# Merged input transfers, unchecked expert index, and a reordered last layer norm in an attention-free MoE block

## The diff under test

The weights of the keys stand in one array with the transposed input, so one transfer brings the key weights and the first sequence; the value and query weights go first on ScalarE's queue. A copy of b2 for each of the 128 partitions stands behind W2 in one array, so an expert has two transfers in place of three. The expert's index is read by a call that leaves out the run-time assertion of its bounds. At the end the third norm of sequences 5 and 6 is issued by token tile, with the last sequence's roots in between; VectorE takes the second statistics of tile 0 ahead of the first statistics of tile 1, and the epsilon scaling of tile 1 after its scaling. The last sequence's result goes through other buffers (`u_last`, `fin_last`).

```diff
-        xt = sb("xt", [D, B * S])
+        kx = sb("kx", [D, D + B * S])
+        xt, xt_d = kx[:, D:D + B * S], kx_d[:, D:D + B * S]
-        wkvqc = sb("wkvqc", [D, 4 * D])
+        wvqc = sb("wvqc", [D, 3 * D])
+        w_kvq = [kx[:, 0:D], wvqc[:, 0:D], wvqc[:, D:2 * D]]
...
-        w2 = [sb(f"w2_{s}", [128, NF, D]) for s in range(R * TOP_K)]
-        b2 = [sb(f"b2_{s}", [128, D]) for s in range(R * TOP_K)]
+        w2 = [sb(f"w2_{s}", [128, NF + 1, D]) for s in range(R * TOP_K)]
+        b2 = [w2[s][:, NF, :] for s in range(R * TOP_K)]
...
+        u_last, fin_last = y[(B - 1) % 2], u[(B - 1) % 2]
...
-            sp.dma_start(xt[:, 0:S], xt_d[:, 0:S]).then_inc(in_xt[0], 16)
-            sp.dma_start(wkvqc[:, D:3 * D], wkvqc_d[:, D:3 * D]).then_inc(in_vq, 16)
+            sp.dma_start(kx[:, 0:D + S], kx_d[:, 0:D + S]).then_inc(in_xt[0], 16)
...
-                    expert.append(sp.value_load(top_i[b % R][0:1, k:k + 1], min_val=0, max_val=E - 1))
+                    expert.append(nc.values_load(
+                        top_i[b % R][0:1, k:k + 1], engines=(ET.SP,), min_val=0, max_val=E - 1,
+                        skip_runtime_bounds_check_because="the index search over E columns gives 0 to E - 1"))
...
                     sp.dma_start(w2[s][:, :, :].rearrange("p c d -> p (c d)"),
-                                 w2_d[bass.ds(e, 1), :, :].rearrange("e p n -> (e p) n")).then_inc(w2_in[s], 16)
-                    sp.dma_start(b2[s][:, :], b2_d[bass.ds(e, 1), :].partition_broadcast(128)
-                                 .rearrange("p e d -> p (e d)")).then_inc(b2_in[s], 16)
+                                 w2b_d[bass.ds(e, 1), :, :].rearrange("e p n -> (e p) n")).then_inc(w2_in[s], 16)
...
-            act.dma_start(wkvqc[:, 0:D], wkvqc_d[:, 0:D]).then_inc(in_k, 16)
-            act.dma_start(wkvqc[:, 3 * D:4 * D], wkvqc_d[:, 3 * D:4 * D]).then_inc(in_c, 16)
+            act.dma_start(wvqc[:, 0:2 * D], wvqc_d[:, 0:2 * D]).then_inc(in_vq, 16)
+            act.dma_start(wvqc[:, 2 * D:3 * D], wvqc_d[:, 2 * D:3 * D]).then_inc(in_c, 16)
...
+            def norm3_tile(b, t):
+                if t == 0:
+                    act.wait_ge(out_dma[b % 2], 16 * (b // 2))
+                    act.wait_ge(shift_ok[2], b + 1)
+                a = nc.scalar.activation(fin[b % 2][:, t, :], u[b % 2][:, t, :], ACT.Identity,
+                                         bias=shift[2][b % R][:, t:t + 1], scale=rstd[2][b % R][:, t:t + 1])
+                if t == NT - 1:
+                    a.then_inc(fin_ok, 1)
...
             load_sqrt()
-            norm3(5)
+            norm3_tile(5, 0)
             root_last(1, 0)
-            norm3(6)
+            norm3_tile(5, 1)
+            norm3_tile(6, 0)
+            root_last(2, 0)
             root_last(1, 1)
-            root_last(2, 0)
+            norm3_tile(6, 1)
             root_last(2, 1)
...
             scale_last(0)
+            pair_stats_last(2, 0, u_last, u_last_ok[0])
             stats_place_last(1)
-            pair_stats_last(2, 0, u[(B - 1) % 2], u_last_ok[0])
             center_last(1)
-            scale_eps_last(1)
             scale_last(1)
             invert_root_last(2, 0)
-            pair_stats_last(2, 1, u[(B - 1) % 2], u_last_ok[1])
+            scale_eps_last(1)
+            pair_stats_last(2, 1, u_last, u_last_ok[1])
             finish_last(0)
```

More of the change, by code:

```diff
@@ L9 @@
 AX = mybir.AxisListType
+ET = mybir.EngineType
 ATTN_EPS = 1e-6
@@ L13, with attention_free_moe_block @@
 TOP_K = 2
-def attention_free_moe_block(nc, xt_d, x_d, wkvqc_d, w1b_d, w2_d, b2_d, wr_d, rows_d, ident_d, out_d):
+def attention_free_moe_block(nc, kx_d, x_d, wvqc_d, w1b_d, w2b_d, wr_d, rows_d, ident_d, out_d):
     B, S, D = x_d.shape
     E = w1b_d.shape[0]
-    NF = w2_d.shape[2] // D
+    NF = w2b_d.shape[2] // D - 1
     F = NF * D
@@ L139, in attention_free_moe_block @@
         last_out_ps = [out_ps[0][:, 0:D], h_ps[0][0][:, 0:D]]
-        in_k = sem("in_k")
         in_vq = sem("in_vq")
@@ L194, in attention_free_moe_block @@
         w2_in = [sem(f"w2_in{s}") for s in range(R * TOP_K)]
-        b2_in = [sem(f"b2_in{s}") for s in range(R * TOP_K)]
         h_in_ps = [sem(f"h_in_ps{k}") for k in range(TOP_K)]
@@ L266, in store_last @@
                 sp.dma_start(out_d[B - 1, t * 128:(t + 1) * 128, :],
-                             fin[(B - 1) % 2][:, t, :]).then_inc(out_dma[(B - 1) % 2], 16)
+                             fin_last[:, t, :]).then_inc(out_dma[(B - 1) % 2], 16)
             fetch(0)
@@ L295, in project_first @@
                 pe.wait_ge(in_xt[b], 16)
-                pe.wait_ge(in_k if n == 0 else in_vq, 16)
+                pe.wait_ge(in_xt[0] if n == 0 else in_vq, 16)
                 if b == 1 and n == 2:
                     pe.wait_ge(q_tanh_ok, 1)
-                pe.matmul(first_kvq_ps[b][n], wkvqc[:, n * D:(n + 1) * D], xt[:, b * S:(b + 1) * S], start=True,
+                pe.matmul(first_kvq_ps[b][n], w_kvq[n], xt[:, b * S:(b + 1) * S], start=True,
                           stop=True).then_inc(ready, 1)
@@ L306, in project @@
                 pe.wait_ge(in_xt[pieces(GB * g) - 1], 16)
-                pe.matmul(kvq_ps[g % 2][n][:, :], wkvqc[:, n * D:(n + 1) * D], xt[:, g * GS:(g + 1) * GS],
+                pe.matmul(kvq_ps[g % 2][n][:, :], w_kvq[n], xt[:, g * GS:(g + 1) * GS],
                           start=True, stop=True).then_inc(ready, 1)
@@ L775, in halve_wc @@
                 dve.wait_ge(in_c, 16)
-                nc.vector.tensor_scalar(wc_half[:, :], wkvqc[:, 3 * D:4 * D], 0.5, None, ALU.mult).then_inc(wc_ok, 1)
+                nc.vector.tensor_scalar(wc_half[:, :], wvqc[:, 2 * D:3 * D], 0.5, None, ALU.mult).then_inc(wc_ok, 1)
             def add_x(b):
@@ L870, in weigh_b2 @@
                 for k in range(TOP_K):
-                    dve.wait_ge(b2_in[TOP_K * (b % R) + k], 16 * (b // R + 1))
+                    dve.wait_ge(w2_in[TOP_K * (b % R) + k], 16 * (b // R + 1))
                 dve.wait_ge(w_top_ok, b + 1)
@@ L904, in scale_w2_last @@
                 dve.wait_ge(w2_in[s], 16 * (b // R + 1))
-                nc.vector.tensor_scalar(w2[s][:, :, :], w2[s][:, :, :], w_top[b % R][:, k:k + 1], None,
+                nc.vector.tensor_scalar(w2[s][:, 0:NF, :], w2[s][:, 0:NF, :], w_top[b % R][:, k:k + 1], None,
                                         ALU.mult).then_inc(w2_scaled_ok[k], 1)
@@ L967, in scale_last @@
                 dve.wait_ge(last_std_ok[1][t], 1)
-                dve.wait_ge(fin_ok, b - 1)
-                nc.vector.scalar_tensor_tensor(out=u[b % 2][:, t, :], in0=x1_beta[b % R][:, t, :],
+                dve.wait_ge(z_ok, b - 1)
+                nc.vector.scalar_tensor_tensor(out=u_last[:, t, :], in0=x1_beta[b % R][:, t, :],
                                                scalar=last_std[1][t][:, :], in1=z[:, t, :], op0=ALU.mult,
@@ L977, in finish_last @@
                 dve.wait_ge(last_stats_ok[2][t], 1)
-                dve.wait_ge(out_dma[b % 2], 16 * (b // 2))
-                nc.vector.tensor_scalar(fin[b % 2][:, t, :], u[b % 2][:, t, :], last_stats[2][t][:, 0, 1:2],
+                dve.wait_ge(fin_ok, b - 1)
+                nc.vector.tensor_scalar(fin_last[:, t, :], u_last[:, t, :], last_stats[2][t][:, 0, 1:2],
                                         last_rstd[2][t][:, :], ALU.subtract, ALU.mult).then_inc(fin_last_ok[t], 1)
@@ L1365 @@
     arrays = {
-        "xt": X.transpose(2, 0, 1).reshape(D, B * S),
+        "kx": _np.concatenate([_np.asarray(inputs["L0_attn_Wk"]), X.transpose(2, 0, 1).reshape(D, B * S)], axis=1),
         "x": X,
-        "wkvqc": _np.concatenate([_np.asarray(inputs["L0_attn_W" + n]) for n in "kvqc"], axis=1),
+        "wvqc": _np.concatenate([_np.asarray(inputs["L0_attn_W" + n]) for n in "vqc"], axis=1),
         "w1b": _np.concatenate([W1, _np.asarray(inputs["L0_ffn_b1"]).reshape(E, NF, D).transpose(0, 2, 1)], axis=2),
-        "w2": W2.reshape(E, NF, D, D).transpose(0, 2, 1, 3).reshape(E, D, NF * D),
-        "b2": _np.asarray(inputs["L0_ffn_b2"]),
+        "w2b": _np.concatenate([W2.reshape(E, NF, D, D).transpose(0, 2, 1, 3).reshape(E, D, NF * D),
+                                _np.broadcast_to(_np.asarray(inputs["L0_ffn_b2"])[:, None, :], (E, 128, D))], axis=2),
         "wr": _np.asarray(inputs["L0_ffn_Wr"]),
```

## What the kernel has to compute

```python
def _L0_attn_ref(X, Wq, Wk, Wv, Wc):
    V = jnp.einsum('bld,de->ble', X, Wv)
    K = jnp.exp(jnp.einsum('bld,de->ble', X, Wk))
    K_factor = jnp.cumsum(K, axis=1) + EPS
    S = jnp.cumsum(K * V, axis=1) / K_factor
    Q = jax.nn.sigmoid(jnp.einsum('bld,de->ble', X, Wq))
    return jnp.einsum('bld,de->ble', S * Q, Wc)

def _L0_ffn_ref(x, W1, b1, W2, b2, Wr, br, gamma, beta):
    rw = jax.nn.softmax(x.mean(axis=1) @ Wr + br, axis=-1)
    ...
    tk_w, tk_i = jax.lax.top_k(rw_tok, TOP_K)
    tk_w = jax.nn.softmax(tk_w, axis=-1)
    h = jax.nn.gelu(jnp.einsum('nd,edf->enf', x_flat, W1) + b1[:, None, :], approximate=False)
    expert_out = jnp.einsum('enf,efd->end', h, W2) + b2[:, None, :]
    ...
    y = out + x
    return (y - mu) / jnp.sqrt(var + LN_EPS) * gamma + beta

x = _layernorm(x + _L0_attn_ref(x, ...), axis=-1)
x = _layernorm(x + _L0_ffn_ref(x, ...), axis=-1)
```

## Baseline

| what | us |
|---|---|
| median of 3 executions | 88.77 |
| lowest and highest | 88.66, 89.19 |
| the profiled execution | 88.92 |
| its span in the trace | 87.1 |
| TensorE busy | 80.9 (93%) |
| VectorE busy | 71.9 (83%) |
| ScalarE busy | 60.2 (69%) |
| GpSimd busy | 43.6 (50%) |

### Profiler output for the unedited kernel

One profiled execution on the slowest core, in us unless ns is written; L12 is line 12 of the kernel. 1 busy time (PEld: TensorE's weight loads), 2 busy tenths in 40 slices (PEclk: granted clock), 3 DMA queues, 4 the chain that ended last, 5 costly groups with the idle time before them and its releaser, 6 DMA issues.

```text
span 87.1 us, 1986 instructions
## 1 busy us (share of the span) xinstructions
PE 80.9 (93%) x504; PEld 70.5 (81%) x504; DVE 71.9 (83%) x264; ACT 60.2 (69%) x161; POOL 43.6 (50%) x77
## 2 busy tenths in 40 slices
PE   6999998999999999999999999999999999999700
PEld 6976456548998889989999999899899999999600
DVE  1049999999999989999999999996596679289790
ACT  2334078896944796359858708986999994999840
POOL 0006024039325340896570544978658799877400
PEclk9999999999999999999999999999999999999995
DMA  1985990058248707798648717913874886220122
GB/s 29 227 285 153 207 271 5 0 173 297 73 86 215 241 13 147 249 265 245 189 104 196 251 18 197 281 63 63 205 247 105 213 255 190 60 60 8 53 67 60
DMA packets 12780, 13.22 MB, mean 152 GB/s; under 512 B 1248, under 2 KB 8288, under 8 KB 12768
## 3 DMA queue, kind: packets, MB, share of 16 engines
q1 hardware_dynamic: 12480, 12.96, 53.2%
q10 hardware_dynamic: 288, 0.13, 0.5%
HBM read 12.03 MB, written 1.05 MB: 150 GB/s over the span
## 4 chain that ended last, share of the span: by engine, by line
PE 67%; DVE 22%; issue 4%; ACT 1%; POOL 1%; DVEq 0%; POOLq 0%
PE bank L402 28%; PE bank L417 25%; DVE k_inv L753 6%; PE bank L441 4%; PE bank L322 4%; DVE kv_sum L757 3%; DVE k_sum L748 3%; PE bank L347 2%; PE bank L361 2%; DVE stats L788 1%; DVE kv_gate L764 1%; PE bank L299 1%; DVE o_t L771 1%; DVE res L782 1%; POOL rstd L1246 1%
## 5 line engine op out<-in xcount | busy, mean ns | idle before, releaser
L402 PE MATMUL bank<-x_t,w1b 128*128 128x256 f32 x128 | 31.6, 383 | 0.0
L1246 POOL TENSOR_TENSOR rstd<-var_eps,neg_half 128x2 f32<-128x2 f32 x22 | 17.6, 799 | 25.7 <-DVE var_eps L799 25.3
L417 PEld LDWEIGHTS bank<-w,h_t 128*128 128x128 f32 x224 | 26.7, 192 | 0.6
L417 PE MATMUL bank<-w,h_t 128*128 128x128 f32 x224 | 27.1, 276 | 0.0
L598 ACT ACTIVATE h_t<-bank,w1b 128x256 f32<-128x256 f32 x64 | 25.6, 474 | 0.9 <-PE bank L402 0.6
L402 PEld LDWEIGHTS bank<-x_t,w1b 128*128 128x128 f32 x128 | 22.6, 190 | 3.0 <-DMA w1b<-in_w1b 0.8
L753 DVE RECIPROCAL k_inv<-k_sum 128x256 f32<-128x256 f32 x8 | 14.0, 1747 | 0.1
L575 ACT ACTIVATE x<-res,shift,rstd 128x128 f32<-128x128 f32 x16 | 7.0, 486 | 5.8 <-POOL shift L1252 5.8
L1238 POOL TENSOR_TENSOR kv<-k_exp,v_sb 128x256 f32<-128x256 f32 x8 | 5.8, 725 | 6.8 <-ACT v_sb L563 6.1
L748 DVE TENSOR_TENSOR_SCAN k_sum<-ones,k_exp 128x256 f32<-128x256 f32 x8 | 5.4, 676 | 4.5 <-ACT k_exp L558 4.5
L307 PE MATMUL bank<-xt,wkvqc 128*128 128x512 f32 x18 | 8.9, 602 | 0.0
(11 more groups left out here) (77 smaller groups left out, 119.1 us busy)
## 6 DMA issues: line engine op xcount, KB each, us to landing
w1b<-in_w1b SPq DMA_DIRECT2D x16, 258.0 KB, 3.3
w<-in_w SPq DMA_DIRECT2D x16, 256.0 KB, 3.8
b<-in_b SPq DMA_DIRECT2D x16, 64.0 KB, 3.5
x_tok<-in_x SPq DMA_DIRECT2D x1, 896.0 KB, 8.4
out<-fin SPq DMA_DIRECT2D x7, 128.0 KB, 1.8
xt<-in_xt SPq DMA_DIRECT2D x3, 256.0 KB, 4.3
xt<-in_xt SPq DMA_DIRECT2D x2, 128.0 KB, 3.0
rows<-in_rows SPq DMA_DIRECT2D x1, 132.0 KB, 5.9
```

Of the source, the lines that this page charges most:

```text
L402: mm = pe.matmul(h_ps[k][half][:, (c % 2) * S:(c % 2 + 1) * S], w1b[s][:, c * D:(c + 1) * D], x1_t[b % R][:, :], start=True, stop=True)
L417: mm = pe.matmul(out_ps[k][:, t * D:(t + 1) * D], h_t[k][:, c, t * 128:(t + 1) * 128], w2[s][:, c, :], start=(c == 0), stop=(c == NF - 1))
L1246: nc.gpsimd.tensor_tensor(rstd[n][b % R][:, :], var_eps[n][b % R][:, :], neg_half[:, :], ALU.pow).then_inc(rstd_ok[n], 1)
```

## Measured

Run time stayed within half a per cent, down by 0.29%.

| | before | changed |
|---|---|---|
| median of 22 executions | 88.64 us | 88.50 us |
| lowest and highest | 88.21, 89.19 | 88.19, 88.75 |
| profiled execution | 88.92 us | 88.23 us |
| its span | 87.1 us | 86.4 us |

The ratio of the changed kernel to the one before is 0.9971, 95% interval 0.9958 to 0.9984. On 88.64 us that is 0.26 us less (0.14 to 0.37); the medians differ by 0.14 us, the means (88.70 and 88.45 us) by 0.24 us, and the fastest execution is the same to 0.02 us. The two profiled executions differ by 0.69 us, much more than the kernels do, so this pair of traces alone must not be read as the effect of the change.

What follows compares the result with a forecast made beforehand. Input, then VectorE was taken to bound the start, VectorE's chain the middle until 27.85 us, then TensorE, and last-tile steps the end; plus 0.1, 0, minus 0.25 turned 88.77 into 88.6 us, range 88.0 to 89.2.

Steps and rivals of the forecast that it cites:

- The start: Warm-up to first exponential: earlier merged transfer gains nothing, lands 0 to 0.3 us later, most likely 0.1 us visible.
- The middle: Expert fetches lose the assertion and b2 issues, but no fetch stands on the chain of waits: counted 0.
- The end: Last tile: 0.33 us of tile 0 statistics off, 0.14 us epsilon scaling moved; 0.25 of 0.47 us kept as gain.
- the 0.22 us that the forecast allowed for waits: Last tile: the part of 0.47 us of VectorE work not counted as gain, because waits replace it.
- The rival: Start: merged transfer lands well after 4.1 us, TensorE idles, projections stretch, 0.7 us lost: 89.2 us; no own chance given.

## Afterwards

### Why the prediction was right in the time and wrong in two of its terms

The forecast was 88.6 us, a change within 1%, from plus 0.1 us at the start, nothing in the middle and minus 0.25 us at the end, 0.15 us less in sum. Measured was a ratio of 0.9971 (0.9958 to 0.9984), 88.64 to 88.50 us in the median, 0.26 us less by the ratio.

**The main cause** of those 0.26 us: the inputs of the first key projection land 0.1 to 0.3 us earlier, because none of them comes over ScalarE's DMA queue any more. Of that 0.16 us reach the first exponential, and the reordered end gives another 0.09 us. Two traces with equally fast first matmuls show it, the changed kernel's and a second one of the unchanged kernel: the first exponential starts at 4.54 against 4.70 us, the last finishing step ends at 84.34 against 84.59 us. That is 0.25 us, of which 0.16 us are there when the first exponential starts, and 0.09 us arise behind the last matmul. Two traces with slow first matmuls agree on the start: 5.00 us with the merged first transfers alone, 5.16 us in the unchanged kernel. That 0.25 us of one pair of traces equals 0.26 us of the timings is in part luck: single executions of either kernel differ by more, and the fastest of the two kernels took 88.21 and 88.19 us. The timings of single parts are too coarse to confirm the split: the merged first transfers alone gave a ratio of 0.9983 (0.9958 to 1.0007), the reordered end alone 1.000 (0.9974 to 1.0026).

**The start, wrong in sign.** The step that failed was that the key weights land hardly ahead of the last warm-up matmul, so that an earlier transfer gains nothing, and that the larger transfer lands up to 0.3 us later. The first projection did wait for the key weights: with the warm-up taken out of the kernel before, its exponential still started at 5.21 us, as with it (5.16 and 5.21 us in two traces with slow matmuls). The first tokens were there before: the 3.0 us that the forecast gave them is the median of two transfers, the first took 2.9 us. In the profile the warm-up filled the wait, so it looked like the limit, because its recorded end, 4.11 us, overlaps the projection. Piece by piece it leaves room at 3.90 us, and the projection started at 3.94 us. And the merged transfer lands earlier: without warm-up the first projection started at 3.71 us in the changed kernel and at 3.99 us before. Exchanging the first two transfers between the issuing engines moved it back to 4.03 us, so the queue decides and not the size. The sum of landed bytes from which I expected a delay did not show: 192 KB on SyncE's queue took 2.8 to 3.0 us, as the 128 KB there had taken 2.9 us. With the warm-up in place the projection started at 3.90 us with the merged transfers alone and at 3.84 us in the changed kernel, so not all of the earlier landing is gained.

The Trainium skill says in "DMA: Bandwidth & Descriptors", section "Issuing engines are not separate DMA queues", that all issuing engines' transfers run on the same DMA engines and that a second issuing engine only saves issue time. The issue time is seen here: the second sequence's tokens are issued at 1.20 in place of 1.66 us. But the queue also moved the landing by 0.2 to 0.3 us: the first transfer from ScalarE took 3.0 to 3.2 us, the first from SyncE 2.8 to 3.0 us. That measurement decides.

**The middle, right.** The expert fetch did get shorter: from the end of the index search to the issue of the first W1 it took 0.98 us before (15.36 to 16.34) and 0.70 us after (14.68 to 15.38). From the first product with the inverse keys on VectorE (at 9.11 us after the change) to the end of the last matmul it is 72.52 us with and without it, so nothing arrives at the end.

**The end, right in sign, too large.** The end is the last norm of the last 128 tokens (tile 1): statistics, centring, scaling, then statistics and finish once more. I had counted 0.47 us of VectorE work as taken off or moved, and kept 0.25 us of it; 0.09 us came (2.80 to 2.71 us behind the last matmul). What failed is the size of the waits that replace that work. Taking the statistics of tile 0 out did start the centring of tile 1 0.21 us earlier. But the scaling behind it also needs the root that ScalarE takes of tile 1's statistics, and the 0.22 us that the forecast allowed for waits were not worked out from that path. From the start of the statistics over the root to the scaling it is 0.96 us in the changed kernel: the root ends at 82.43 us and the scaling follows at 82.63 us, 0.20 us later, as in tile 0 before the change, where the timeline names the root as what the scaling waited for (0.19 us). Before, the same stretch took 1.05 us, so 0.09 us was all that could be gained, whatever left VectorE. The chain of waits names the centring instead, whose record ends last, at 82.49 us; but before the change the scaling started 0.04 us behind the end of the centring, now it starts 0.14 us behind it. Moving the 0.14 us epsilon scaling then had nothing left to gain ahead of the scaling. This is read from the times of the rows; no run moved the root.

**The sum** came close to the measurement by luck, because the two errors were opposite: the start was about 0.26 us better than forecast (0.16 us gained in place of 0.1 us lost), the end 0.16 us worse.

**The rival,** a merged transfer that lands late and stretches the first projections, did not come about. But long first projections do occur, for another reason: the unchanged kernel showed its first exponential at 5.16 us in one execution and at 4.70 us in another. That is why the two profiled executions lay 0.69 us apart, of which 0.46 us separate the two traces of one and the same program at the first exponential. Both the old first transfers and the merged ones have been seen at either speed, so it cannot be read from the pair that the change brings the fast start.

What stays open: why a transfer on ScalarE's queue lands later than one on SyncE's, and how often each of the two kernels has slow first matmuls; five traces are too few for a share, and unequal shares would move the ratio too. No run kept the key weights apart and on SyncE's queue, so what the merging itself is worth there is not shown.

### What to carry to other kernels

When an engine is kept busy until its inputs come, take the filler out once and look at what the first real instruction waits for; the chain of waits can't show it. Compare two traces only where the state that neither kernel controls is the same, here the duration of one matmul shape at the start; a second trace of the unchanged kernel was enough to turn 0.62 us into 0.16 us. Price an instruction that is taken out by the wait that then ends last, here another engine's root, and not by its duration.

### What the runs showed of the hardware that was not expected

- **Two transfers issued at the same moment (0.74 and 0.75 us) land at different times by issuing engine.** In eight traces the first one on SyncE's queue took 2.8 to 3.0 us and the first one on ScalarE's 3.0 to 3.2 us; within each trace the latter was 0.2 to 0.3 us longer, whether it held 64, 128 or 192 KB.
- **The moment at which the matmuls speed up differs between executions of one program.** Successive pieces of 128x256 start 0.43 us apart and later 0.22 us apart (634 and 379 ns long), which is about the ratio of TensorE's two levels, 1.2 and 2.4 GHz. TensorE had been at work since 0.78 us in all traces with warm-up, yet the warm-up took 3.14 us in one and 3.32 or 3.33 us in the others, and the ten pieces behind it 2.48 or 3.66 us in two executions of the kernel before. The granted clock does not show it: in the windows of the trace of before it stands at 1.00 while the matmuls are slow. These are two windows of that trace (the last three columns are granted clock, DMA share and GB/s):

```profile
2.50:3.50 1.00, 1.00 (x7) 1.00 (x7) 0.00 (x0) 0.45 (x1) 0.00 (x0) 1.00 0.98 297
3.50:4.50 1.00, 1.00 (x5) 0.82 (x5) 0.00 (x0) 0.00 (x0) 0.00 (x0) 1.00 0.85 161
```

The Trainium skill states in "TensorE: Matmul & The Clock Gate", section "Part 1: The HAM clock gate", that the number of slow matmuls at the start varies from run to run of the same kernel; the two traces of the kernel before agree, with 2.48 and 3.66 us for the ten pieces.

- **VectorE and GpSimd hold each other up at the start.** The scan of the first key-value products took 1.16 us in the trace of before, where GpSimd's next product ran from 7.93 to 8.66 us beneath it, and 0.62 us in the changed one, where that product had ended at 7.30 us. The two rows of before:

```profile
8.05 1.16 DVE L757 TENSOR_TENSOR_SCAN kv_sum<-ones,kv 128x256 f32<-128x256 f32 x1
```

```profile
7.93 0.73 POOL L1238 TENSOR_TENSOR kv<-k_exp,v_sb 128x256 f32<-128x256 f32 x1 [0.67 <-ACT k_exp L558]
```

The Trainium skill's "SBUF — State Buffer", section "SBUF: two separate sides", says that the two engines share a pair of ports which one holds for a whole instruction. The trace agrees roughly: GpSimd's product ran on for 0.61 us after the scan's start, and the scan took 0.54 us longer. In the trace with the reordered end alone it hit the other side: the scan took 0.63 us and GpSimd's product 1.20 us, though its record starts first (8.04 against 8.10 us).
